# An embedding MLP: the gathers of one table spread among those of the other chunks, and a thirteenth tile copied by rows

### Which function is being tuned?

```
ue = user_emb[user_ids]
ie = item_emb[item_ids]
se = jax.vmap(lambda t, idx: t[idx], in_axes=(0, 1), out_axes=1)(sparse_tables, sparse_features)
concat = jnp.concatenate([ue, ie, se.reshape(se.shape[0], -1)], axis=-1)   # (2048, 1792)
h = jax.nn.relu(concat @ W1 + b1)                                          # (2048, 128)
y = jax.nn.sigmoid(h @ W2 + b2)                                            # (2048, 1)
```

### Which lines change?

Thirteen tiles of table 21 are copied by rows (7.5 by SyncE, 5.5 by ScalarE, in an order of tiles given), where twelve were. Its chunk's remaining gathers, those of table 20 and one tile of table 21, are put one at a time behind other chunks' quads; the last gathers are then those of the chunk before, of two tables, and its last quad is the one done as single tiles. Jobs of the fifth table's chunk may be placed once their own tiles' copies are due. A slice of any table but the last is loaded with one DMA of 128 partitions (two or three before). The carry-over of a single tile's sum stands behind its transposes, where all four stood ahead of the first.

```diff
-SP_TILES, ACT_TILES = 7, 5
+SP_COPIES = [(t, 0, P) for t in (4, 5, 8, 9, 12)] + [(14, 0, P // 2)] + [(t, 0, P) for t in (2, 3)]
+ACT_COPIES = [(t, 0, P) for t in (6, 7, 10, 11, 13)] + [(14, P // 2, P)]
...
     parts = [(c, q * TOGETHER, TOGETHER) for c in range(chunks) for q in range(quads)]
-    final = max(n for n, part in enumerate(parts) if gathers_for(*part))
-    parts[final:final + 1] = [(parts[final][0], parts[final][1] + t, 1) for t in range(TOGETHER)]
-    ready, count = [], 0
+    last = parts.index((final, tiles - TOGETHER, TOGETHER))
+    parts[last:last + 1] = [(final, t, 1) for t in range(tiles - TOGETHER, tiles)]
+    gathers, apart = [], [(single_chunk, f, t) for f, t in gathers_for(single_chunk, 0, tiles)]
     for part in parts:
-        count += len(gathers_for(*part))
+        if part[0] < single_chunk:
+            gathers += [(part[0], f, t) for f, t in gathers_for(*part)]
+            if part[0] > 0 and part[1] // TOGETHER % 2 == 0 and apart:
+                gathers.append(apart.pop(0))
...
+    def single_behind(t):
+        behind = 0
+        for copies, beside in ((SP_COPIES, copied_beside), (ACT_COPIES, copy_beside[-1])):
+            for n, (of, _, _) in enumerate(copies):
+                if of == t:
+                    behind = max(behind, 2 + beside * rows_of(copies[:n + 1]) // rows_of(copies))
+        return behind
...
-        if part[0] == (SINGLE_FIELD + 2) // per_chunk:
-            behind = max(behind, copy_beside[-1] + 1)
+        if part[0] == single_chunk:
+            behind = max([behind] + [single_behind(t) for t in range(part[1], part[1] + part[2]) if (SINGLE_FIELD, t) in singles])
...
-        def load_parts(k):
-            rows = min(REACH, in_last - k * REACH)
+        def load_parts(i):
+            if SCANS[i // SLICES] < fields - 1:
+                return [(0, P, REACH)]
+            rows = min(REACH, in_last - i % SLICES * REACH)
...
                     if j == alone[0]:
                         multiply(j - 1)
+                    turn(j)
+                    carry_over(j)
+                    if j == alone[0]:
                         for i in (j - 2, j - 1):
                             for q in finish_behind.get(i, []):
                                 if q != last_quad:
                                     head(q * TOGETHER, TOGETHER)
-                        carry_over(j)
-                        carry_over(j + 1)
-                        carry_over(j + 2)
-                        carry_over(j + 3)
-                    turn(j)
                     if j > alone[0]:
                         head(jobs[j - 1][1], 1)
                     multiply(j)
```

More of the change, by code:

```diff
@@ L49 @@
 SCANNED = 5
-BLOCKS = [(0, t) for t in range(LAST_TILES, LAST_TILES + SP_TILES + ACT_TILES)]
+BLOCKS = [(0, t) for t in sorted({t for t, _, _ in SP_COPIES + ACT_COPIES})]
 def rec_mlp(nc, user_ids, item_ids, sparse_ids, user_emb, item_emb, sparse_tables, W1, b1, W2, b2,
@@ L85, in rec_mlp @@
     singles = [(SINGLE_FIELD, t) for _, t in BLOCKS]
+    assert [t for _, t in singles] == list(range(LAST_TILES, LAST_TILES + len(singles)))
     split_at = {(a - 1) * tiles + (4 + 2 * k if k < SLICES - 1 else tiles - 1): a * SLICES + k for a in range(1, tables) for k in range(SLICES)}
@@ L105, in gathers_for, with rows_of @@
                 if (f, t) not in scan_at and (f, t) not in singles]
+    single_chunk = (SINGLE_FIELD + 2) // per_chunk
+    final = kept_from - 1
+    assert single_chunk == kept_from
     parts = [(c, q * TOGETHER, TOGETHER) for c in range(chunks) for q in range(quads)]
-    final = max(n for n, part in enumerate(parts) if gathers_for(*part))
-    parts[final:final + 1] = [(parts[final][0], parts[final][1] + t, 1) for t in range(TOGETHER)]
-    ready, count = [], 0
+    last = parts.index((final, tiles - TOGETHER, TOGETHER))
+    parts[last:last + 1] = [(final, t, 1) for t in range(tiles - TOGETHER, tiles)]
+    gathers, apart = [], [(single_chunk, f, t) for f, t in gathers_for(single_chunk, 0, tiles)]
     for part in parts:
-        count += len(gathers_for(*part))
+        if part[0] < single_chunk:
+            gathers += [(part[0], f, t) for f, t in gathers_for(*part)]
+            if part[0] > 0 and part[1] // TOGETHER % 2 == 0 and apart:
+                gathers.append(apart.pop(0))
+    assert not apart
+    def rows_of(copies):
+        return sum(end - first for _, first, end in copies)
+    def single_behind(t):
[5 more added lines that the diff above has]
+        return behind
+    ready = []
+    for part in parts:
+        count = max([gathers.index((part[0], f, t)) + 1 for f, t in gathers_for(*part)], default=0)
         behind = max(scans_for(*part), default=-1) + 1
-        if part[0] == (SINGLE_FIELD + 2) // per_chunk:
-            behind = max(behind, copy_beside[-1] + 1)
-        ready.append((GATHER_LEAD_US + GATHER_US * count if gathers_for(*part) else 0.0, behind, part))
+        if part[0] == single_chunk:
+            behind = max([behind] + [single_behind(t) for t in range(part[1], part[1] + part[2]) if (SINGLE_FIELD, t) in singles])
+        ready.append((GATHER_LEAD_US + GATHER_US * count if count else 0.0, behind, part))
     jobs, after = [], [[] for _ in scan]
@@ L266, in loaded @@
         def loaded(i):
-            return sum(len(load_parts(m % SLICES)) for m in range(i % LOADS, i + 1, LOADS)) * DMA_INC
+            return sum(len(load_parts(m)) for m in range(i % LOADS, i + 1, LOADS)) * DMA_INC
         def banks_of(n):
@@ L303, in rec_mlp, with row_copies @@
         all_rows = sparse_tables.bitcast(U8).rearrange("f v e -> (f v e)")
-        single_offsets = relu_h[0:1, singles[0][1] * P:(singles[-1][1] + 1) * P].bitcast(I32)
-        def row_copies(queue, which, at, count):
+        single_from = singles[0][1]
+        single_offsets = relu_h[0:1, single_from * P:(single_from + len(singles)) * P].bitcast(I32)
+        def row_copies(queue, which, copies, at, count):
+            n = max(n for n in range(len(copies)) if rows_of(copies[:n]) <= at)
+            t, first, _ = copies[n]
+            first += at - rows_of(copies[:n])
+            at = (t - single_from) * P + first
             _, starts = nc.values_load_multi_w_load_instructions(
@@ L311, in row_copies @@
                 skip_runtime_bounds_check_because="VectorE has put them between the first and the last row")
-            for n, start in enumerate(starts, at):
-                t, p = singles[n // P][1], n % P
+            for p, start in enumerate(starts, first):
                 queue.dma_start(place(SINGLE_FIELD, t)[p:p + 1, :].bitcast(U8),
@@ L323, in _ @@
             sp.dma_start(eye[:], ident).then_inc(eye_loaded, DMA_INC)
-            shares = P * SP_TILES // SP_ROWS
+            shares = rows_of(SP_COPIES) // SP_ROWS
             done = 0
@@ L331, in _ @@
                     sp.wait_ge(tail_clear, 1)
-                for first, end, rows in load_parts(i % SLICES):
+                for first, end, rows in load_parts(i):
                     sp.dma_start(table[i % LOADS][first:end, :rows * emb], table_rows(i, first, end, rows)).then_inc(table_loaded[i % LOADS], DMA_INC)
@@ L347, in _ @@
                     for n in range(done, end):
-                        row_copies(sp, mybir.EngineType.SP, n * SP_ROWS, SP_ROWS)
+                        row_copies(sp, mybir.EngineType.SP, SP_COPIES, n * SP_ROWS, SP_ROWS)
                     done = end
@@ L365, in _ @@
             pool.wait_ge(pair_rows_ready, 1)
-            for n, (c, first, count) in enumerate(parts):
-                q = first // TOGETHER
-                if n == quads:
+            for n, (c, f, t) in enumerate(gathers):
+                q = t // TOGETHER
+                if c > 0 and gathers[n - 1][0] == 0:
                     pool.wait_ge(field_rows_ready, 1)
[L370 to L374, removed]
+                if RING <= c < kept_from and (c, t) != (gathers[n - 1][0], gathers[n - 1][2]) and (t % TOGETHER == 0 or job_at[c - RING, t] != job_at[c - RING, t - 1]):
+                    pool.wait_ge(turned, job_at[c - RING, t] + 1)
+                if job_at[c, t] in alone:
+                    done = gathered_last[t % TOGETHER]
                 else:
                     done = gathered[c % RING][q] if c < kept_from else gathered_kept[c - kept_from][q]
[L377 to L381, removed]
+                if c == 0:
+                    gather((user_emb, item_emb)[f + 2], 0, pair_rows[:, f + 2, t:t + 1], place(f, t), done)
+                else:
+                    gather(sparse_rows, f * sparse_vocab * emb, field_rows[:, t, f:f + 1], place(f, t), done)
         @block.vector
@@ L571, in _ @@
                 split(i, 0)
-            copies = P * ACT_TILES // ACT_ROWS
+            copies = rows_of(ACT_COPIES) // ACT_ROWS
             for n in range(len(scan)):
@@ L581, in _ @@
                         act.wait_ge(offsets_ready, DMA_INC)
```

(2 more changed lines are left out.)

### What does the profiler show before the change?

One profiled execution on the slowest core, in us unless ns is written; L12 is line 12 of the kernel. 1 busy time (PEld: TensorE's weight loads), 2 busy tenths in 40 slices (PEclk: granted clock), 3 DMA queues, 4 the chain that ended last, 5 costly groups with the idle time before them and its releaser, 6 DMA issues.

```text
span 482.6 us, 9425 instructions
## 1 busy us (share of the span) xinstructions
PE 470.2 (97%) x2304; PEld 405.7 (84%) x2304; DVE 302.3 (63%) x354; ACT 103.5 (21%) x176; POOL 350.9 (73%) x375
## 2 busy tenths in 40 slices
PE   7999999999999999999999999999999999999966
PEld 3888888888888888888888888888888888888835
DVE  5887766657655676566556775667646765666410
ACT  4811211221011212121102121112010221222023
POOL 5777777777777777777777777777777777777750
PEclk9999999999999999999999999999999999999988
DMA  7983445345423444444334543334535443333680
GB/s 177 219 191 29 66 65 66 33 64 104 67 29 30 63 68 65 68 66 69 66 28 34 98 53 43 66 68 66 67 27 66 68 59 36 28 29 26 24 25 2
DMA packets 23689, 30.40 MB, mean 63 GB/s; under 512 B 11177, under 2 KB 13249, under 8 KB 23634
## 3 DMA queue, kind: packets, MB, share of 16 engines
q0 software_dynamic: 11840, 12.15, 31.8%
q1 hardware_dynamic: 10202, 17.25, 13.3%
q10 hardware_dynamic: 1592, 0.39, 0.4%
HBM read 29.75 MB, written 0.01 MB: 62 GB/s over the span
## 4 chain that ended last, share of the span: by engine, by line
POOL 71%; issue 23%; PE 2%; DMA 2%; ACT 1%; POOLq 0%; DVE 0%; ACTq 0%
POOL x L358 69%; POOL x_kept L358 2%; DMA x_kept<-L_rec_sparse_tables_dram,field_rows 1%; PE h_ps L692 1%; PE spread_ps L701 1%; ACT relu_h L565 0%; DMA pair_ids<-in_r_user_ids_dram 0%; POOLq L152 0%; PE pick_ps L671 0%; PE xt_ps L671 0%; PE h_ps L683 0%; PE pick_ps L692 0%; PE pick_ps L683 0%; ACT y L597 0%; ACT xt L559 0%
## 5 line engine op out<-in xcount | busy, mean ns | idle before, releaser
L358 POOL DMA_INDIRECT x<-L_rec_sparse_tables_dram,field_rows x320 | 302.0, 944 | 97.7 <-issue 97.7
L615 PE MATMUL pick_ps<-high,mask 128*128 128x448 f32 x896 | 331.7, 371 | 1.0 <-DVE picked L418 0.7
L615 PE MATMUL pick_ps<-low,mask 128*128 128x448 f32 x896 | 327.9, 366 | 1.0 <-DVE low L397 1.0
L418 DVE TENSOR_TENSOR picked<-pick_ps,one_hot 128x448 f32<-128x448 f32 x128 | 120.5, 944 | 130.2 <-PE pick_ps L615 130.1
L615 PEld LDWEIGHTS pick_ps<-high,mask 128*128 128x128 f32 x896 | 168.4, 188 | 15.0 <-ACT high L540 1.5
L615 PEld LDWEIGHTS pick_ps<-low,mask 128*128 128x128 f32 x896 | 168.7, 188 | 14.1 <-DVE low L397 2.0
L559 ACT COPY xt<-xt_ps 128x512 f32<-128x512 f32 (+1 forms) x56 | 32.2, 575 | 301.1 <-PE xt_ps L671 190.9
L426 DVE TENSOR_REDUCE x_kept<-picked 128x64 f32<-128x896 f32 x66 | 71.4, 1085 | 2.2
L406 DVE TENSOR_TENSOR mask<-spread_ps,held 128x896 fp32r<-128x896 f32 x65 | 70.1, 1080 | 0.0
L692 PE MATMUL h_ps<-xt,w 128*128 128x512 f32 (+1 forms) x116 | 60.9, 609 | 0.0
L397 DVE TENSOR_TENSOR low<-xt_ps,high 128x448 fp32r<-128x448 f32 x65 | 40.1, 617 | 23.0 <-ACT xt_ps L551 23.0
(11 more groups left out here) (56 smaller groups left out, 79.8 us busy)
## 6 DMA issues: line engine op xcount, KB each, us to landing
x_kept<-L_rec_sparse_tables_dram SPq DMA_DIRECT2D x896, 0.2 KB
table<-L_rec_sparse_tables_dram SPq DMA_DIRECT2D x35, 392.0 KB
x_kept<-L_rec_sparse_tables_dram ACTq DMA_DIRECT2D x640, 0.2 KB
x<-L_rec_sparse_tables_dram,field_rows POOLq DMA_INDIRECT x320
table<-L_rec_sparse_tables_dram SPq DMA_DIRECT2D x20, 52.5 KB
w<-in_L_rec_W_dram SPq DMA_DIRECT2D x1, 896.0 KB, 9.4
table<-L_rec_sparse_tables_dram SPq DMA_DIRECT2D x15, 56.0 KB
x_kept<-L_rec_sparse_tables_dram,field_rows POOLq DMA_INDIRECT x18, 5.6
```

The costliest lines, as they stand in the source:

```text
L358: nc.gpsimd.indirect_dma_start(out=to, out_offset=None, in_=source, in_offset=bass.IndirectOffsetOnAxis(ap=rows, axis=0), element_offset=o ...
L418: nc.vector.tensor_tensor(picked[n % 2][:, :, s].rearrange("p e s -> p s e"), banks_of(n)[k][:, :half].rearrange("p (s e) -> p s e", e=emb ...
L615: return nc.tensor.matmul(banks_of(n)[b][:, :half], mask[n % MASKS][:, k, :], part[i % PARTS][:, b * half:(b + 1) * half], start=(k == 0 a ...
```

### What were the times without the change?

| | |
|---|---|
| time, median of 3 runs | 483.84 us (483.65 to 484.54) |
| the profiled execution | 484.45 us |
| its span in the profile | 482.6 us |
| TensorE busy | 470.2 us (97%), 2304 matmuls |
| GpSimd busy | 350.9 us (73%), 375 instructions |
| VectorE busy | 302.3 us (63%) |
| ScalarE busy | 103.5 us (21%) |
| granted TensorE clock, mean | 0.993 |

### What was predicted before the run?

It took TensorE and GpSimd as full; 3.0 us of wait, 1 to 1.5 of slow products and transposes, 0.8 of carry-overs, 0.5 in heads, less 0.5 of new waits, gave 483.8 - 4.9 = 478.9 us, range 477.2 to 482.0.

### Did it help?

The kernel now needs 3.3% more time.

The kernel with the change took 499.77 us (median of 4 runs, 498.45 to 501.26) against 483.75 us before in the same session: a ratio of 1.033, 95% interval 1.0292 to 1.0369. The change costs 16 us. The profiled execution took 501.26 us, its span is 499.5 us.

A forecast was written before the change was run, and what follows sets the result against it.

The forecast's parts named there:

- ScalarE's denser row copies: Beside the scans: 704 row copies for 640, sixteen taking 6.42 us, delay moves; about 486 us; slower by over 0.2%: chance 0.07.
- a delay would be absorbed: In the scans: a job's product comes a step after its transposes, so late moves from ScalarE should not cost time.
- two engines were full: At the kernel's end: TensorE never rests until 458 us, and GpSimd issues gathers of 944 ns with gaps of 0.30 us.
- its last gather: GpSimd's end: one gather less saves 1.25 us; the last starts near 464.6 us, not 465.86, and should not bind.
- The tail: Behind the scans: wait, slow products and transposes, carry-overs and twelve heads, less new waits, give some 5 us.
- The wait of 2.98 us for a gather: Behind the scans: TensorE stands still before one of the fifth table's last gathers; this goes, 3.0 us.
- the slow products behind it: After that wait: two passes of 1.92 us should take about 1 us; with transposes, about 1 to 1.5 us gained.
- the row of carry-overs: At the end: the last three, 0.83 us, fall into waits for copies; 0.8 us gained.
- six gathers were still to start: At the scans' end, about 458.8 us, before the change: the prediction read seven gathers still to go on GpSimd.
- quad's work moved ahead of the scans' end: Two of the fifth table's quads are turned among the scans, so one quad's work, about 1.4 us, moves ahead.

### Why was the prediction wrong?

It forecast 478.9 us, faster by 1%; the change measured 499.8 us, slower by 3.3%.

**The step that failed.** The prediction named ScalarE's denser row copies (704 in place of 640, sixteen in 6.42 us) as the strongest way to a slower time, priced them at 486 us, and put them aside because the product of a job comes a scan step after its transposes, so that a delay would be absorbed. Both the absorption and the price were wrong. A buffer of one step takes up a single late copy. It does not take up a backlog that grows from step to step. The mean load should have been compared with the mean step. ScalarE needs about 3.4 us for a group of 8 rows with the loading of its addresses; two groups stand here between the end of a split's copy at 95.69 us and a move at 102.55, 6.86 us for two (timeline of ScalarE, kernel after):

```profile
95.15 0.54 ACT L585 COPY xt_ps<-table 128x448 f32<-128x448 f32 x1 [0.76 <-DVE low L431]
95.97 6.49 ACTq L349 DMA_DIRECT2D x_kept<-L_rec_sparse_tables_dram  x16
102.55 0.59 ACT L593 COPY xt<-xt_ps 128x512 f32<-128x512 f32 x1 [6.87 <-issue]
```

The copies are spread over 56 scans. That makes 80 x 3.4 / 56 = 4.9 us a scan before and 88 x 3.4 / 56 = 5.3 after. The splits (2.7 us, beside 25 of the 56) and the moves (0.6 us, at four of five) add 1.7. The sums are an estimate of 6.5 and 7.0 us, and the step before was (417.9 - 40.9) / 56 = 6.7 us. ScalarE was nearly full, with room for about 0.2 us a step, though the page says 21% busy. After the change it was overrun by about 0.3 us in each of 56 steps, an estimate of 17 us; the scans ended 21.4 us later.

**The main cause, shown.** The loss is the half tile of row copies put on ScalarE's queue. With thirteen tiles and the rest as changed, but those 64 copies issued by SyncE, the kernel took 480.55 us, 0.989 of the time before (0.9863 to 0.9919), and TensorE did not wait among the scans. That run also has one job of the fifth table five scans later. With this job as late, that table's last job behind the scans and the 64 copies still on ScalarE, the kernel took 496.62 us (1.0254), so the placement is worth some 3 us and the copies the rest. With the thirteenth tile undone on both queues it took 479.46 us (0.9906). With the old order and 128 rows more on ScalarE it took 526.1 us. ScalarE's last copy came at 417.9 us before, at 439.9 with 704 rows and at 462.7 with 768, and the last scan ended at 458.8, 480.2 and 501.5 us.

**How the lag reached TensorE.** Not through the product, where the prediction looked: waits of products for ScalarE's move are 0.5 us in all. It came through the transposes. A job placed at a scan with a split shares a PSUM tile with that split and waits for it: 6.5 us in seven waits. And a job placed behind scan 44 stood still for 7.9 us; its own rows were copied at 327.1 us, when TensorE had been ready since 322.3. After three of the stops the products ran slowly (0.58 us for 0.37), which with the slow transposes there makes up some 5 of the other 6.5 us. Placing the jobs of that table later takes this stop away, but with that alone the kernel took 496.6 us: a wait of 4.1 us came in its place. The near placement was mostly a symptom.

**The wrong picture of the bound.** The prediction said that two engines were full, TensorE and GpSimd. There was a third that was nearly full, the ScalarE queue. SyncE's is close to it: its last copy came at 445.6 us with 960 rows and at 463.3 with 1024. With GpSimd relieved of one gather its last gather started at 463.84 us after the change, in time for its job, but the thirteenth tile itself brought nothing that shows: in the new order the kernel is as fast with twelve tiles (0.9906 of the time before) as with thirteen (0.9891), within the intervals.

**What was right.** The tail. The wait of 2.98 us for a gather, the slow products behind it and the row of carry-overs were forecast to give some 5 us; from the last scan to the sigmoid it took 21.6 us before and 17.1 after, and the kernel without the thirteenth tile was 4.9 us under the kernel before in its session (479.46 against 484.33). The share of each of the three was not measured alone. Two readings beside them were not exact. When the scans ended, six gathers were still to start and a seventh was under way. And no quad's work moved ahead of the scans' end: both kernels have 52 jobs among the scans, and three full quads and the four single tiles behind them.

**Left open.** With the 704 copies stretched over 61 scans in place of 56, to 11.5 a scan as before, the time was that of before (486.50 us, ratio 1.0006) and not the 4.5 us better that the new tail should give. One wait of 3.3 us was left, at two splits in neighbouring scans, and the scans ended at 464.2 us. Whether a different placing of groups among the splits would win the rest was not tried.

The Trainium skill says, on the page "Trainium Kernel Development and Optimization" under "Key Constraints", that DMAs issued from several engines share the same DMA engines, so that spreading them saves only issue time. The runs fit this: the same 1664 copies, 64 of them issued by another engine, took the time from 499.8 to 480.6 us (over two sessions, and with the 3 us of the moved job in it). What was saved there is issue time, and on ScalarE it was worth more than all that the change had gained.

### What carries over to other kernels?

Count the time in which an engine issues DMAs as work of that engine: its busy share leaves it out. Before you add to a queue that also feeds another engine, put its mean load for one step (issue, address loads, copies) beside the mean step; a buffer absorbs a late step, not a rate. And when a change holds several parts, measure the part with the new load alone: here the reordering was worth 1%, and 64 small DMAs on the wrong queue turned it into a loss of 3%.

### What did the runs show of the hardware?

A row copy of 256 bytes with an address from a register is dear to issue: 2.74 us for eight on ScalarE, and 3.4 us with the loading of their addresses. 64 more of them put ScalarE's last copy 22 us later (417.9 to 439.9 us). On SyncE 32 of them took 11.6 to 12.1 us.

A stop can cost more than its length. Over the stop of 7.9 us and what followed, 320 to 335 us, TensorE's granted clock had a mean of 0.66. From 331.5 to 334.8 us it was 0.50, the lower level (1.2 GHz), and a product of 448 columns took 0.58 us in place of 0.37; from 335.5 us it was 1.00 again (2.4 GHz). This did not follow every stop: behind one of 0.99 us, at 232 us in the same kernel, the products kept their pace.
